# Linear attention and a mixture feed-forward block on 8 cores: the transposes of keys and queries between the output halves, another order at the passage to the output loop and in the first two chunks

## Chip, cores and metric

One Trainium2 chip, 8 cores, one program on all of them. The metric is the device time of the slowest core in microseconds.

## What is computed

Layer 1 is linear attention with a quadratic feature map over 4 sequences of 4096 tokens, then a residual and a layer norm; layer 2 is a feed-forward network, whose expert is chosen for each sequence by a small router on the sequence's last row, then again a residual and a norm. Cut to what matters:

```python
q = (x @ Wq.T).reshape(B, T, 16, 16); k = (x @ Wk.T).reshape(B, T, 16, 16)
v = (x @ Wv.T).reshape(B, T, 16, 64)
qf, kf = _feature_map(q), _feature_map(k)      # norm over 16, then the outer product with itself / 4
def step(state, xs):                            # by chunks, causal
    att = where(mask, einsum('bhik,bhjk->bhij', qb, kb), 0)
    o = einsum('bhij,bhjv->bhiv', att, vb) + einsum('bhik,bhkv->bhiv', qb, state)
    state = state + einsum('bhck,bhcv->bhkv', kb, vb)
z = einsum('bthk,bthk->bth', qf, cumsum(kf, axis=1))[..., None]
x = _layernorm(x + (o / (z + EPS_Z)).reshape(B, T, 1024) @ Wo.T)
sel = argmax(softmax(gelu(x[:, -1] @ Wp1 + bp1) @ Wp2 + bp2))      # one expert for each sequence
h = gelu(x @ W1[sel] + b1[sel])
x = _layernorm(x + 0.3 * ((h @ W2[sel] + b2[sel]) @ Wo2 + bo))
```

## The kernel before

Two cores share a sequence; each owns one half of its tokens, 16 chunks of 128. There are no transfers between cores: a core computes the state of the other half as well, and scales it by 0 or 1.

Every engine has its instruction order written out by hand, and named semaphores join them. A `wait_ge` holds everything behind it on its engine. There are three stages.

**State pass** (chunks `ci` 0 to 31: 16 of the other half, then 16 own). TensorE makes for each chunk the keys product (`qk`, L393; for own chunks queries as well), two halves of the values (`values`, L428) and adds the chunk into the state in PSUM (`state`, L443 and L446). ScalarE squares the keys (`squares`, L727), copies values to SBUF (L736), takes the standard deviation (`deviations`, L742), copies keys away (`keep`, L748) and for own chunks writes out the running state (`prefix`, L764 and L765). VectorE sums the variance (`var`, L989), scales (`scale`: reciprocal L997, product L999, then the gamma product L1004) and makes the features (`key_features`, the large multiply at L1031). The product of chunk n waits on TensorE until chunk n - 2 is scaled, as two PSUM banks take turns. GpSimd loads the x tiles (L208), six of them in turn.

**Output loop** (own chunks `i` 0 to 15). On TensorE, in order: `output(i, 0)` and `output(i, 1)`, each of transposed queries times the running state (L526), the remainder of it (L530), and masked scores times values (L537); `kq(i + 2)`, seven transposes of keys and queries (L487, L489, L490); `scores(i + 1, u)` (L507); `wo(i - 1, w)` (L555); `oT(i)` (L545); `qfT(i + 1, half)` (L497). ScalarE copies the transposes out (`kq` L803, `qfT` L809, `oT` L828), squares the scores (L822) and applies the norm. VectorE divides (L1130 to L1134), adds the residual (L1144), makes the features of later queries (L1031) and the norm's statistics. GpSimd, in order: two masks (L248), two weight gathers (L252, L258 or L290; from turn 5 on), two masks, `even_odd(i + 3)` (L241), which lays out the queries that `kq` transposes. `kq(i)` waits for `even_odd(i)`. All transposes go through two PSUM banks in the order `T_ORDER`, where `kq(i + 2)` already stands ahead of `oT(i)`, so that list is not touched.

**Feed-forward**: 4 stretches of 512 tokens, L676, L701 and L713, with TensorE at work without a pause.

What follows is the code that the diff touches.

## Time and profile before

| what | us |
|---|---|
| median of 3 runs | 663.58 |
| lowest and highest of them | 661.35 and 695.68 |
| the profiled execution's own time | 659.16 |
| its span on the slowest core, core 1 | 657.3 |
| spans of the 8 cores | 650.4 to 657.3 |
| TensorE busy in core 1 | 605.4 (92%) |
| VectorE, ScalarE, GpSimd busy | 331.9, 304.2, 159.4 |

The profile is one execution. Times in its rows are microseconds from the start of the span of core 1, a row's last bracket is the idle time of the engine before it and what ended that. PE is TensorE's matmuls, PEld its weight loads, DVE VectorE, ACT ScalarE, POOL GpSimd, SP the queue that issues loads. Ends of matmuls are modelled. The granted clock is the share of full speed (2.4 GHz) that TensorE had. In the span of 657.3 us the state pass takes up to about 213, the output loop to about 369, the feed-forward half the rest.

### The profile page before, as it was taken

The numbers are of one execution on the slowest core, as the hardware profiler recorded it, in microseconds if no ns is written. First come the engines' busy times: TensorE is split into PE (matmuls) and PEld (weight loads), VectorE is DVE, ScalarE is ACT, GpSimd is POOL, SyncE is SP. The second block draws the span as 40 slices with busy tenths as digits, with TensorE's granted clock in tenths as the row PEclk, the third lists the DMA queues.
The fourth block names the chain that finished last, engine by engine and source line by source line (L and its number), as shares of the span: only waits on it lengthen the run. The fifth ranks groups of instructions, "written<-read, shape, count | busy, mean of one in ns | idle before, by whom it ended". The sixth has DMA issues, their size and how long they took to land.

```text
span 657.3 us, 12606 instructions; the slowest of 8 cores (650.4 to 657.3 us)
## 1 busy us (share of the span) xinstructions
PE 605.4 (92%) x4283; PEld 312.2 (47%) x4283; DVE 331.9 (50%) x754; ACT 304.2 (46%) x485; POOL 159.4 (24%) x210
## 2 busy tenths in 40 slices
PE   0789999999998899899898999999999999999994
PEld 0345555455544565555555444444444444444442
DVE  5087886789888656867876510061004300350016
ACT  0133333555666647677877455125313531353123
POOL 4000010322112323457756403231002200130000
PEclk9999999999999688899989999999999999999998
DMA  8953367332300201199946893011301121020003
GB/s 133 153 118 53 51 90 130 49 50 34 49 1 32 98 2 33 34 183 190 190 100 114 150 170 64 1 55 42 65 1 63 66 25 40 33 96 1 1 0 160
DMA packets 33293, 48.03 MB, mean 73 GB/s; under 512 B 19648, under 2 KB 19664, under 8 KB 32848
## 3 DMA queue, kind: packets, MB, share of 16 engines
q0 software_dynamic: 9136, 23.09, 22.7%
q1 hardware_dynamic: 24096, 24.15, 13.7%
q8 instruction: 36, 0.59, 0.4%
q14 instruction: 25, 0.20, 0.1%
HBM read 57.71 MB, written 8.39 MB: 101 GB/s over the span
## 4 chain that ended last, share of the span: by engine, by line
PE 79%; DVE 5%; ACT 5%; issue 3%; DVEq 3%; DMA 3%; POOL 0%; ACTq 0%; POOLq 0%
PE p L676 17%; PE p L701 17%; PE p L428 13%; PE p L713 8%; PE p L393 6%; PE p L555 6%; DMA wproj<-xo 3%; PE p L443 2%; ACT qfT L809 2%; PE p L507 2%; DVEq L998 1%; PE p L537 1%; ACT att L822 1%; PE p L526 1%; PE p L497 1%
## 5 line engine op out<-in xcount | busy, mean ns | idle before, releaser
L676 PE MATMUL p<-x1T,wproj 128*128 128x512 bf16 x512 | 111.5, 379 | 0.0
L701 PE MATMUL p<-wo_h,pre 128*128 128x512 bf16 x512 | 111.2, 379 | 0.0
L428 PE MATMUL p<-wproj 128*128 128x512 bf16 x480 | 108.7, 379 | 0.0
L1253 DVE SCALAR_TENSOR_TENSOR xr<-p,feat 128x1024 f32<-128x1024 f32 x8 | 9.8, 1224 | 190.9 <-PE p L713 190.9
L701 PEld LDWEIGHTS p<-wo_h,pre 128*128 128x128 bf16 x512 | 50.1, 98 | 60.4
L676 PEld LDWEIGHTS p<-x1T,wproj 128*128 128x128 bf16 x512 | 49.9, 98 | 60.8 <-issue 1.1
L428 PEld LDWEIGHTS p<-wproj 128*128 128x128 bf16 x480 | 46.8, 98 | 53.6
L248 POOL TENSOR_SCALAR_AFFINE_SELECT att<-att 128x512 bf16<-128x512 bf16 x64 | 51.9, 835 | 66.7 <-ACT att L822 66.6
L910 ACT ACTIVATE wo_h<-p,cf 128x512 bf16<-128x512 f32 x64 | 42.7, 687 | 47.7 <-PE p L676 47.7
L736 ACT CAST vx<-p 128x512 bf16<-128x512 f32 x64 | 37.6, 590 | 51.7 <-PE p L428 50.2
L1031 DVE TENSOR_TENSOR feat<-xn 128x2048 bf16<-128x2048 bf16 x47 | 60.7, 1291 | 0.8 <-issue 0.8
L919 ACT ACTIVATE xn<-p,cf 128x512 bf16<-128x512 f32 x32 | 22.0, 687 | 84.1 <-PE p L701 84.1
L319 POOL TENSOR_TENSOR feat<-vx,wproj 128x1024 f32<-128x1024 bf16 x8 | 17.1, 2138 | 165.4 <-DVE st L1271 136.1
L713 PE MATMUL p<-xn 128*128 128x512 bf16 x256 | 55.9, 379 | 0.0
L393 PE MATMUL p<-wproj 128*128 128x256 bf16 (+1 forms) x256 | 48.0, 331 | 4.2 <-DVE att L999 4.2
L713 PEld LDWEIGHTS p<-xn 128*128 128x128 bf16 x256 | 25.0, 98 | 30.2
L822 ACT ACTIVATE att<-p 128x512 bf16<-128x512 f32 x64 | 35.3, 613 | 2.4 <-PE p L507 2.4
L809 ACT COPY qfT<-p 128x1024 bf16<-128x1024 bf16 x32 | 32.9, 1029 | 6.8 <-PE p L497 6.6
L555 PE MATMUL p<-wo_h,oT 128*128 128x512 bf16 x128 | 34.6, 420 | 0.1
L932 ACT ACTIVATE qfT<-xr,st 128x1024 f32<-128x1024 f32 (+1 forms) x16 | 19.4, 1214 | 30.7 <-DVE st L1238 30.7
L393 PEld LDWEIGHTS p<-wproj 128*128 128x128 bf16 x256 | 23.1, 99 | 21.7 <-issue 5.2
L989 DVE TENSOR_REDUCE st<-att 128x16 f32<-128x256 f32 (+1 forms) x32 | 17.6, 551 | 25.5 <-ACT att L727 21.9
(189 smaller groups left out, 791.6 us busy)
## 6 DMA issues: line engine op xcount, KB each, us to landing
xr<-xres SPq DMA_DIRECT2D x16, 512.0 KB, 5.6
out<-qfT SPq DMA_DIRECT2D x15, 512.0 KB, 2.6
wproj<-xo POOLq DMA_DIRECT2D x16, 256.0 KB, 5.6
wproj<-xw POOLq DMA_DIRECT2D x16, 256.0 KB, 3.9
wproj<-wv POOLq DMA_DIRECT2D x4, 512.0 KB, 19.2
wo_h<-wo POOLq DMA_DIRECT2D x1, 2048.0 KB, 18.7
xn<-wo POOLq DMA_DIRECT2D x2, 1024.0 KB, 16.9
pre<-wk SPq DMA_DIRECT2D x4, 256.0 KB, 4.8
```

Source lines behind the costliest of these rows:

```text
L248: eng.affine_select(a4, a4, pattern=[[0, 4], [1, 128]], compare_op=ALU.is_ge, fill=0.0, base=0, channel_multiplier=-1).then_inc(s["mask"], 1)
L393: ins = eng.matmul(qkb[n % 2][:, c0:512], x[:, 128 * k:128 * (k + 1)], wqk3[:, k, c0:512], start=(k == 0), stop=(k == 7))
L428: ins = eng.matmul(vb[n % 3], x[:, 128 * k:128 * (k + 1)], wv3[:, k, 512 * w:512 * (w + 1)], start=(k == 0), stop=(k == 7))
L555: ins = eng.matmul(pp[n % 2][:, 512 * w:512 * (w + 1)], OT[i % 2][:, 128 * k:128 * (k + 1)], WO[:, 1024 * k + 512 * w:1024 * k + 512 * (w ...
L676: ins = eng.matmul(g, W1E[:, 2048 * k + 128 * ft:2048 * k + 128 * (ft + 1)], x1t3[:, k, :], start=(k == 0), stop=(k == 7))
L701: ins = eng.matmul(g, W2E[:, 1024 * f + 128 * dt:1024 * f + 128 * (dt + 1)], HSB[:, 512 * f:512 * (f + 1)], start=(f == 0), stop=(f == 15))
L713: ins = eng.matmul(pp[n % 2][:, 512 * w:512 * (w + 1)], RT[:, 512 * k + 128 * tc:512 * k + 128 * (tc + 1)], WO2[:, 1024 * k + 512 * w:1024 ...
L736: eng.copy(v3[:, 8 * w:8 * (w + 1), 0:64], vb[n % 3].rearrange("p (h c) -> p h c", c=64)).then_inc(s["v"], 1)
L809: eng.copy(QFT[:, 2048 * (i % 2) + 1024 * half:2048 * (i % 2) + 1024 * (half + 1)], t).then_inc(s["t"], 1)
L822: eng.activation(att[i % 2][:, 512 * u:512 * (u + 1)], sb[n % 2], AF.Square, scale=0.25).then_inc(s["s"], 1)
L910: eng.activation(HSB[:, 512 * ft:512 * (ft + 1)], g, AF.Gelu, bias=CF[:, C_B1 + ft:C_B1 + ft + 1]).then_inc(s["g"], 1)
L1031: return eng.tensor_tensor(dst.rearrange("p (h d i) -> p h d i", d=8, i=16), window(x, 0, [[24, 16], [0, 8], [1, 16]]), window(x, 0, [[24, ...
```

## The change

Three edits of order; no instruction is added or taken away, and no tile moves.

- In the output loop `kq(i + 2)` for `i` from 1 to 13 is issued between the two halves of the output on TensorE. ScalarE's order there stays.
- At the passage: on TensorE `kq(0)` comes ahead of the values of the last chunk, `scores(0, 0)` ahead of `state(30)`, `state(31)` behind all four scores. On ScalarE `kq(0)`, a value copy, `scores(0, 0)` and the other value copy come ahead of `prefix(15)`, and `keep(30)` goes behind `router(0)`.
- At the start: on ScalarE `deviations(0)` and `squares(1)` come ahead of the value copies of chunk 0; on VectorE the features of chunk 0 come behind the scaling of chunk 1. For this `key_features` is split into `key_shift` and the rest.

```diff
--- before.py
+++ after.py
@@ -614,21 +614,21 @@
 
 
 
+            eng.wait_ge(s["v"], 4 * NO - 2)
+            kq(0)
             values(2 * NO - 1, 0)
+            eng.wait_ge(s["cr"], 2 * NO)
+            scores(0, 0)
             state(2 * NO - 2)
             values(2 * NO - 1, 1)
-            eng.wait_ge(s["v"], 4 * NO - 2)
-            kq(0)
             eng.wait_ge(s["v"], 4 * NO - 1)
             qfT(0, 0)
-            eng.wait_ge(s["cr"], 2 * NO)
-            scores(0, 0)
             eng.wait_ge(s["v"], 4 * NO)
             scores(0, 1)
-            state(2 * NO - 1)
             qfT(0, 1)
             scores(0, 2)
             scores(0, 3)
+            state(2 * NO - 1)
             router(0)
             eng.wait_ge(s["cr"], 2 * NO + 1)
             eng.wait_ge(s["wo"], 16)
@@ -636,9 +636,9 @@
                 output(i, 0)
                 if i == 0:
                     kq(1)
+                elif i + 2 < NO:
+                    kq(i + 2)
                 output(i, 1)
-                if i > 0 and i + 2 < NO:
-                    kq(i + 2)
                 if i + 1 < NO:
                     scores(i + 1, 0)
                     scores(i + 1, 1)
@@ -726,15 +726,14 @@
                     eng.wait_ge(s["var"], q_n(ci - 1) + 1)
                 eng.activation(sqb[:, c0:512], qkb[n % 2][:, c0:512], AF.Square).then_inc(s["sq"], 1)
 
-            def values(ci):
-                for w in range(2):
-                    n = 2 * ci + w
-                    eng.wait_ge(s["v_ps"], n + 1)
-                    if w == 0 and ci >= NO:
-                        eng.wait_ge(s["st_ps"], ci - NO + 1)
-                    v3 = vx[ci % NO].rearrange("p (h c) -> p h c", c=VW)
-                    eng.copy(v3[:, 8 * w:8 * (w + 1), 0:64],
-                             vb[n % 3].rearrange("p (h c) -> p h c", c=64)).then_inc(s["v"], 1)
+            def values(ci, w):
+                n = 2 * ci + w
+                eng.wait_ge(s["v_ps"], n + 1)
+                if w == 0 and ci >= NO:
+                    eng.wait_ge(s["st_ps"], ci - NO + 1)
+                v3 = vx[ci % NO].rearrange("p (h c) -> p h c", c=VW)
+                eng.copy(v3[:, 8 * w:8 * (w + 1), 0:64],
+                         vb[n % 3].rearrange("p (h c) -> p h c", c=64)).then_inc(s["v"], 1)
 
             def deviations(ci):
                 c0 = 256 if ci < NO else 0
@@ -766,21 +765,21 @@
 
             eng.wait_ge(s["setup"], 1)
             squares(0)
-            values(0)
             deviations(0)
             squares(1)
+            values(0, 0)
+            values(0, 1)
             deviations(1)
-            for ci in range(1, 2 * NO):
+            for ci in range(1, 2 * NO - 1):
                 if ci == NO + 1:
                     prefix(0)
-                if ci + 1 < 2 * NO:
-                    squares(ci + 1)
+                squares(ci + 1)
                 if ci > NO + 1:
                     prefix(ci - NO - 1)
-                values(ci)
-                if ci + 1 < 2 * NO:
-                    deviations(ci + 1)
-                if ci > NO and ci + 1 < 2 * NO:
+                values(ci, 0)
+                values(ci, 1)
+                deviations(ci + 1)
+                if ci > NO:
                     keep(ci - 1)
                 if ci + 1 == LAST:
 
@@ -859,16 +858,19 @@
                 else:
                     eng.copy(rtf[:, 200:208], t[:, 0:8]).then_inc(s["t"], 1)
 
+            prefix(NO - 2)
+            kq(0)
+            values(2 * NO - 1, 0)
+            scores(0, 0)
+            values(2 * NO - 1, 1)
             prefix(NO - 1)
-            keep(2 * NO - 2)
-            kq(0)
             qfT(0, 0)
-            scores(0, 0)
             scores(0, 1)
             qfT(0, 1)
             scores(0, 2)
             scores(0, 3)
             router(0)
+            keep(2 * NO - 2)
             for i in range(NO):
                 if i == 0:
                     kq(1)
@@ -1032,20 +1034,23 @@
                                          window(x, 0, [[24, 16], [0, 8], [1, 16]]),
                                          window(x, 0, [[24, 16], [1, 8], [1, 16]]), ALU.mult)
 
-            def key_features(ci):
+            def key_shift(ci):
                 k3 = kx[ci % 2].rearrange("p (g f) -> p g f", f=24)[:, :, 0:16]
                 if ci >= NO + 2:
                     eng.wait_ge(s["kc"], ci - NO - 1)
                 shift(k3, 128, 256, 512)
                 if ci >= NO:
                     shift(xn[ci - NO][:, 0:256].rearrange("p (g f) -> p g f", f=16), 128, 0, 256)
+
+            def key_features(ci):
                 wrap(kx[ci % 2])
                 if ci >= 2:
                     eng.wait_ge(s["st_ps"], ci - 1)
                 small_features(kf[ci % 2][:, 2048:2176], kx[ci % 2])
                 main_features(kf[ci % 2][:, 0:2048], kx[ci % 2]).then_inc(s["kf"], 1)
                 if ci == 2 * NO - 1:
-                    eng.tensor_copy(xn[NO - 1][:, 256:512].rearrange("p (g f) -> p g f", f=16), k3)
+                    eng.tensor_copy(xn[NO - 1][:, 256:512].rearrange("p (g f) -> p g f", f=16),
+                                    kx[ci % 2].rearrange("p (g f) -> p g f", f=24)[:, :, 0:16])
 
             def query_wrap(i):
 
@@ -1071,8 +1076,12 @@
                 if ci == 0:
                     eng.wait_ge(s["gb"], 2 * 16)
                 if ci >= 1 and ci != LAST + 1:
+                    key_shift(ci - 1)
+                if ci > 1 and ci != LAST + 1:
                     key_features(ci - 1)
                 scale(q_n(ci), 128, c0, 512)
+                if ci == 1:
+                    key_features(0)
                 if ci == 3:
                     eng.wait_ge(s["cst"], 5 * 16)
                     eng.tensor_scalar(CF[:, C_OMM:C_OMM + 1], CF[:, C_M:C_M + 1], -1.0, 1.0, ALU.mult, ALU.add)
@@ -1084,6 +1093,7 @@
                 if ci == LAST:
 
                     var(LAST + 1, 1, 0, 256, sql)
+                    key_shift(LAST)
                     key_features(LAST)
                     scale(LAST + 1, 1, 0, 256)
                 if ci == LAST + 1:
@@ -1098,6 +1108,7 @@
                     query_features(0)
                 if ci == NO + 6:
                     query_wrap(1)
+            key_shift(2 * NO - 1)
             key_features(2 * NO - 1)
             eng.wait_ge(s["st_ps"], 2 * NO - 1)
             query_small(1)
```

## Rows read from the trace of the kernel before

**Rows 1.** The page's fourth part, the chain that ended last, by line.

```profile
PE p L676 17%; PE p L701 17%; PE p L428 13%; PE p L713 8%; PE p L393 6%; PE p L555 6%; DMA wproj<-xo 3%; PE p L443 2%; ACT qfT L809 2%; PE p L507 2%; DVEq L998 1%; PE p L537 1%; ACT att L822 1%; PE p L526 1%; PE p L497 1%
```

**Rows 2.** The waits: engine and line, releaser, us in total, times, longest.

```profile
ACT kq L803 <- PE p L490: 25.0, 14, 3.4
...
PE p L526 <- ACT qfT L809: 7.4, 9, 1.1
```

**Rows 3.** Timeline of the start: start, length, engine, line, operation, count, idle before.

```profile
30.22 0.42 DVE L989 TENSOR_REDUCE st<-att 128x16 f32<-128x256 f32 x1 [18.21 <-ACT att L727]
...
32.40 0.32 ACT L742 ACTIVATE tmp<-st,cf 128x16 f32<-128x16 f32 x1
...
32.82 0.25 DVE L997 RECIPROCAL tmp<-tmp 128x16 f32<-128x16 f32 x1 [2.18 <-ACT tmp L742]
...
33.90 1.04 PE L393 MATMUL p<-wproj 128*128 128x256 bf16 x8
34.30 0.42 DVE L989 TENSOR_REDUCE st<-att 128x16 f32<-128x256 f32 x1 [0.21 <-issue]
...
37.70 1.03 PE L393 MATMUL p<-wproj 128*128 128x256 bf16 x8 [2.77 <-DVE att L999]
...
42.86 1.05 PE L393 MATMUL p<-wproj 128*128 128x256 bf16 x8
```

**Rows 4.** DMA issues from 6.35 to 6.9 us: count, KB, median us to landing.

```profile
wproj<-xo POOLq DMA_DIRECT2D x2, 256.0 KB, 25.4
```

**Rows 5.** Timeline of the passage, and busy time with granted clock of 214 to 216.

```profile
204.20 0.59 ACT L736 CAST vx<-p 128x512 bf16<-128x512 f32 x1 [0.93 <-PE p L428]
...
212.90 0.69 PE L507 MATMUL p<-kq 32*128 32x256 bf16 x4 [2.48 <-ACT kq L803]
...
213.52 1.06 PE L443 MATMUL p<-vx,feat 128*128 128x65 bf16 x16
...
215.19 1.16 DVE L1111 SCALAR_TENSOR_TENSOR x1T<-x1T,cf,p 128x910 f32<-128x910 f32 x1 [2.77 <-PE p L446]
...
214.00:216.00 2.00, 2.00 (x31) 1.48 (x31) 0.81 (x1) 0.68 (x3) 1.22 (x2) 0.50 0.00 0
```

**Rows 6.** Timeline of a late turn of the output loop, chunk 8.

```profile
301.19 0.42 PE L526 MATMUL p<-pre,qfT 128*128 128x65 bf16 x8 [0.70 <-ACT qfT L809]
301.33 0.52 POOL L241 COPY xn<-xn 128x128 bf16<-128x128 bf16 x2
...
302.06 0.27 PE L487 MATMUL p<-ident,xn 128*128 128x128 bf16 x2
...
302.54 0.39 PE L507 MATMUL p<-kq 32*128 32x256 bf16 x4
...
303.56 1.09 ACT L822 ACTIVATE att<-p 128x512 bf16<-128x512 f32 x2
...
304.22 1.29 DVE L1031 TENSOR_TENSOR feat<-xn 128x2048 bf16<-128x2048 bf16 x1
304.29 2.30 POOL L248 TENSOR_SCALAR_AFFINE_SELECT att<-att 128x512 bf16<-128x512 bf16 x2 [2.44 <-ACT att L822]
```

**Rows 7.** GpSimd's timeline: first masks behind the first and last of eight turns.

```profile
286.88 2.12 POOL L248 TENSOR_SCALAR_AFFINE_SELECT att<-att 128x512 bf16<-128x512 bf16 x2 [2.97 <-ACT att L822]
...
349.81 2.34 POOL L248 TENSOR_SCALAR_AFFINE_SELECT att<-att 128x512 bf16<-128x512 bf16 x2 [2.43 <-ACT att L822]
```

**Rows 8.** Timeline of early turns, chunks 4 and 5.

```profile
262.60 0.52 POOL L241 COPY xn<-xn 128x128 bf16<-128x128 bf16 x2
...
264.51 0.42 PE L526 MATMUL p<-pre,qfT 128*128 128x65 bf16 x8 [0.99 <-ACT qfT L809]
...
266.16 1.90 PE L555 MATMUL p<-wo_h,xn 128*128 128x512 bf16 x8
...
273.72 0.41 PE L526 MATMUL p<-pre,qfT 128*128 128x65 bf16 x8 [1.32 <-DVE xr L1144]
...
275.76 3.08 PE L555 MATMUL p<-wo_h,oT 128*128 128x512 bf16 x8
```

## Prediction

> **What bounds the kernel now.** The table gives the span of core 1, the slowest; every row here is its own. The chain of work that ended last [rows 1] is mostly TensorE, and its largest lines (L676, L701) are the feed-forward half, which the change does not touch; what can move is the time before that starts. So I went to the waits [rows 2]: in the output loop TensorE stands 7.4 us ahead of the transposed-query products (L526) for ScalarE's copy of the queries (L809), and ScalarE stands 25.0 us, 14 times, ahead of its copy of keys and queries (L803) for TensorE's transposes (L490). Then I read the timelines of the three places that the change touches: the start, the passage from the state pass to the output loop, and turns of that loop, late ones and early ones. In each the reader is to see which engine is late for which.
>
> **Part 1, the start.** ScalarE now does deviations(0) and squares(1) ahead of the value copies of chunk 0, and VectorE puts the features of chunk 0 behind scale(1). In the trace [rows 3] the first variance is summed from 30.22 for 0.42 us, so at 30.64; deviations(0) runs only at 32.40, behind the two copies; VectorE's reciprocal follows at 32.82, the second variance at 34.30, and TensorE's keys product of chunk 3, which needs chunk 1 scaled, starts at 37.70 after 2.77 us idle. New, with the old distances: deviations(0) at 30.75, reciprocal at 31.2 (0.42 behind), second variance at 32.7 (1.48 behind), its deviations at 33.15, its reciprocal at 33.6, its scaling by 34.4 (0.8 behind the reciprocal, an estimate: about half of the 1.48, which hold the scaling and the gamma product). TensorE reaches the product at about 34.85, when the one before it (33.90, 1.04 us) ends, and waits for nothing: 37.70 - 34.85 = 2.85 us. squares(1) pushes the copy that the next values product waits for by some 0.1 us, and nothing covers it. Behind it: the next keys product stood at 42.86, closed up behind TensorE's own work; 2.85 earlier that is 40.0, and the scaling of chunk 2, one VectorE round of some 5.6 us behind 34.4, comes at 40.0 too. The features of chunk 0 (1.3 us) end before 37, and state(0) wants them at 39.2: TensorE's values products cover them. The x tile of chunk 3 must have landed: its issue and the one before it have a median of 25.4 us [rows 4]; from 6.4 that is 31.8, 3.0 us in time. I take **-2.8 us**, bounds -2.85 and 0 (tile or VectorE late).
>
> **Part 2, the passage.** Before, kq(0) comes behind values(31,1), TensorE stands 2.48 us ahead of the scores, and state(31) starts at 213.52; its sixteen matmuls take 1.06 us at a granted clock of 0.50, which is the 1.2 GHz level; VectorE's L1111 follows at 215.19, and behind it the first output [rows 5]. New, one by one, with TensorE's and ScalarE's lengths as they are in this stretch (eight values matmuls 1.7, prefix 1.5, copy of values 0.5, of transposes 0.9, a score square 0.6): the values of chunk 30 are copied at 204.20 + 0.59, so kq(0) from 204.9, then values(31,0) to 207.1; ScalarE copies kq(0) behind prefix(14), to 207.5; scores(0,0) at 207.6, state(30) to 208.6, values(31,1) to 210.35. ScalarE's copy of those values now stands ahead of prefix(15): copy 210.5, prefix 211.0, qfT(0,0) 212.4, scores(0,1) 213.3 to 213.9. scores(0,3) on TensorE waits for that buffer, and state(31) is queued behind it: 214.2 instead of 213.52. At full clock it is some 0.5 shorter, and ends at about 215.1 instead of 214.92. So the wait of 2.48 becomes one of 0.5 and one of 1.8, and the output starts 0.2 later; if the clock falls a little later than before, the first products give that back. keep(30), 0.4 us, lands where ScalarE is idle behind router(0); with no such hole it would cost 0.4. I take **0**; bounds -1.5 (the clock does not fall) and +0.7 (state(31) at half clock as well). The Trainium skill says (TensorE: Matmul & The Clock Gate, What's actually happening) that the throttled state is the default and activity releases it; by that, two shorter stands could keep the clock up, which is the -1.5.
>
> **Part 3, the loop.** For chunks 1 to 13 the seven transposes kq(i+2) move from behind output(i,1) to ahead of it; nothing is added. In chunk 8 [rows 6] output(8,1) starts at 301.19 after 0.70 us idle, kq at 302.06 and the next scores at 302.54. The transposes (0.48) would fit the hole. But they also need GpSimd's even_odd (L241), queued behind the masks, and it ends at 301.33 + 0.52 = 301.85: in the old place 0.2 us early, in the new one TensorE waits for it. Then kq runs 302.0 to 302.48, output(8,1) takes 0.87 more (302.06 - 301.19), scores at 303.35, ScalarE's at 303.9 (an estimated 0.5 behind TensorE's; its key copy is out of the way by then), the mask at 304.6 (0.73 behind, as 304.29 - 303.56) against 304.29. Queued behind the waiting transposes are output(8,1), the scores and the wo products; VectorE's divide waits for the first, GpSimd's masks for the second. From its first mask to the next even_odd GpSimd runs without a pause, two gathers among it, so its round closes on itself: idle 2.75 (304.6 - 301.85) instead of 2.44. Eight turns are so, chunks 6 to 13; the idle ahead of their first masks is 2.97 in the first, 2.43 in the last [rows 7], and 21.1 in all; eight times 2.75 is 22.0: **+0.9**. Chunks 1 to 5 have no gathers. In chunk 4 even_odd is done at 263.12 and TensorE stands 0.99 us to 264.51 [rows 8]: kq fits in full, and TensorE's scores come 0.48 earlier; ScalarE's come 0.9 earlier, as its key copy is out of the way too. In chunk 5 the hole of 1.32 ends by VectorE's residual (L1144), so again 0.5 for TensorE. Chunks 1 to 3 have holes of at most 0.3. The lead of GpSimd's first mask at the first gather turn: **-1.1**. One of the eight turns has a slow stretch of TensorE in which GpSimd waits anyway, **-0.2**. In all **-0.4**; the bounds are rivals A and B.
>
> **The sum.** -2.8 + 0 - 0.4 = -3.2 us on a profiled execution of 659.16 (its span is 657.3): 656.0. The runs shown have a median of 663.58 and a lowest of 661.35, 4.4 and 2.2 above the profiled one; with the middle, 3.3, added the forecast is **659.3 us**. That is no measurable change: 2%, 13 us, is what a measurement here can tell.
>
> **The rivals.**
> *A: waiting for GpSimd makes the loop slower, through the clock.* A stand of 1.32 us ahead of L526 in chunk 5 is followed by half clock, where eight wo matmuls take 3.08 us instead of 1.90 [rows 8]; one of 0.70 in chunk 8 is not. In the new order TensorE would stand 1.0 to 1.45 us a turn for even_odd. If the clock falls in six late chunks, that is 1.2 each, of which some 0.2 is absorbed: +6, 662.0, slower than the 659.16 before. It decides from four such falls on (4 x 1.0 against the 3.2 gained). For it: the stands are longer than now. Against it: a stand of 0.99 in chunk 4 had no fall, so a fall is not sure. Chance 0.17, time 665.3.
> *B: GpSimd's round gets shorter.* Its first mask pair takes 2.30 us where VectorE's feature multiply (L1031, 304.22) starts with it [rows 6]; alone a pair takes some 1.2. In the new order I put the multiply 3.45 us behind the end of even_odd and the second mask 3.35: nearly equal. If the mask wins, the round is 1.1 shorter, and TensorE's own 0.70 of idle bounds the gain: about 0.6 a turn over seven, -4. Chance 0.2, time 655.3. The Trainium skill (SBUF — State Buffer, SBUF: two separate sides) calls the port pair of VectorE and GpSimd an exclusive lock whose loser blocks for the whole instruction; that is this mechanism.
> *C: the start gives nothing*, because a tile is late on another core or VectorE's later weight centring binds whatever comes ahead. Against it: in my sum both engines enter that stretch earlier. Chance 0.13, time 659.3 + 2.8 = 662.1.
> The forecast itself has 0.5.
>
> **The numbers.** The forecast alone spans 656 to 662.5. I leave out the outer half of A and the tail of B: 654 to 664.5. Faster by over 2% (below 650.3) needs B, part 2's best bound and more: 0.04. Slower by over 2% (above 676.9) needs a clock that stays down: 0.02. Within: 0.94.
>
> **What would show it.** Step 1: no idle ahead of chunk 3's L393 and the first output product some 3 us earlier. Step 2: state(31) behind the scores, and 1.8 us of idle ahead of the last of them. Step 3: TensorE idle ahead of L487, ended by GpSimd's L241, of 1.0 to 1.4 us in chunks 7 to 13, and none ahead of L526; ScalarE's wait ahead of L803 mostly gone; GpSimd's idle ahead of the first mask near 2.75. If even_odd comes earlier than that, or if ScalarE's copies still bind L526, part 3 is wrong.

## The result, and the profile after

The kernel after takes 667.51 us (median of four runs, 667.18 to 669.41), beside 662.47 us for the kernel before in the same comparison. The ratio is 1.0109, with a 95% interval of 1.0066 to 1.0152: some 7 us slower, where I had written 3.2 us faster and a range that ended at 664.5. That is less than the 2% that I had called measurable, but the interval leaves out 1. In some executions the cores of one die run at a lower granted clock and the time is longer (695.68 us among those before); ratios leave such executions out, and of experiment 1, whose profiled execution is one, the stretches are read on cores 4 to 7 alone. The profiled execution took 667.18 us, against 659.16 before; its spans are 659.1 to 665.2 us, and core 2 is now the slowest.

To see where the time went I took the same marks from both traces on all eight cores: the first product of L416 (TensorE's first value products), the keys product of chunk 31, the first output product (L526) of chunks 0, 2, 6 and 14, and the first product of the feed-forward. The mean of the cores between them, in us:

| stretch | before | after | difference |
|---|---|---|---|
| state pass, L416 to the last keys product | 167.6 | 163.9 | -3.7 |
| passage, to the first output | 17.7 | 18.9 | +1.2 |
| chunks 0 and 1 | 24.8 | 25.4 | +0.6 |
| chunks 2 to 5 | 39.9 | 42.1 | +2.2 |
| chunks 6 to 13 | 70.4 | 78.4 | +8.0 |
| chunks 14 and 15, to the feed-forward | 14.9 | 14.9 | 0 |
| feed-forward | 288.4 | 288.7 | +0.3 |

They add up to +8.6, and the mean span grew from 653.1 to 661.8. The ratio, of the slowest cores' times, is not bound to show the same sum. So the start gave what it promised and more, and the loop, which I had at -0.4, took 10.8. Every rise but one is explained below; the 0.6 of chunks 0 and 1 I leave, since that stretch is partly at half clock and moves by as much between the kernels with the old loop (24.8 to 26.4).

The chain that ended last, by line, of the page after:

```profile
PE p L676 17%; PE p L701 17%; PE p L713 8%; PE p L428 6%; PE p L555 4%; DVEq L1000 3%; DMA wproj<-xo 3%; DVEq L1019 2%; POOL att L248 2%; PE p L393 2%; DVE att L1006 2%; DVE att L1001 2%; PE p L537 1%; PE p L526 1%; DVE xn L1020 1%
```

Beside [rows 1], GpSimd's mask (L248) has entered the list with 2%, and ScalarE's L809 and L822 are no longer among its lines. The waits of core 2, columns as in [rows 2], say what took their place:

```profile
POOL att L248 <- ACT att L821: 72.9, 23, 7.3
...
ACT kq L802 <- PE p L537: 26.1, 13, 3.4
...
PE p L487 <- POOL xn L241: 10.3, 10, 1.5
...
PE p L526 <- ACT qfT L808: 1.9, 2, 1.0
```

TensorE's wait ahead of L526 for ScalarE's copy went from 7.4 (core 1) to 1.9 (core 2; 1.3 on core 1) as foretold, and a new one of 10.3 stands ahead of the transposes (L487), ended by even_odd. The row to notice is ScalarE's: its wait ahead of the key copy (L803 before, L802 now) is as long as before, 26.1, but its releaser changed from L490, the transposes, to **L537, the last products of output(i,1)**. The key tile has two buffers, and `kq` on ScalarE waits in the code until output(i,1) has read the old one: `eng.wait_ge(s["p_ps"], p_o(i - 2, 1) + 1)`. Before, output(i,1) was always done by then. I had read past that line.

Two late turns, timeline of core 2 after:

```profile
292.38 0.52 POOL L241 COPY xn<-xn 128x128 bf16<-128x128 bf16 x2
...
293.05 0.27 PE L487 MATMUL p<-ident,xn 128*128 128x128 bf16 x2 [1.36 <-POOL xn L241]
...
293.43 0.42 PE L526 MATMUL p<-pre,qfT 128*128 128x65 bf16 x8
...
294.36 0.40 PE L507 MATMUL p<-kq 32*128 32x256 bf16 x4
294.52 0.91 ACT L802 COPY kq<-p 128x896 bf16<-128x896 bf16 x1 [2.17 <-PE p L537]
...
295.33 1.09 ACT L821 ACTIVATE att<-p 128x512 bf16<-128x512 f32 x2
...
296.06 2.34 POOL L248 TENSOR_SCALAR_AFFINE_SELECT att<-att 128x512 bf16<-128x512 bf16 x2 [3.16 <-ACT att L821]
...
296.63 1.28 DVE L1033 TENSOR_TENSOR feat<-xn 128x2048 bf16<-128x2048 bf16 x1
...
298.56 0.97 POOL L252 DMA_INDIRECT wproj<-W,idx  x1 [0.16 <-issue]
...
302.62 0.27 PE L487 MATMUL p<-ident,xn 128*128 128x128 bf16 x2 [1.52 <-POOL xn L241]
...
303.07 0.64 PE L526 MATMUL p<-pre,qfT 128*128 128x65 bf16 x8
...
304.69 0.91 ACT L802 COPY kq<-p 128x896 bf16<-128x896 bf16 x1 [2.57 <-PE p L537]
...
306.22 2.34 POOL L248 TENSOR_SCALAR_AFFINE_SELECT att<-att 128x512 bf16<-128x512 bf16 x2 [3.74 <-ACT att L821]
```

Read the first seven rows as one chain. GpSimd ends even_odd at 292.90; TensorE, idle for 1.36, transposes at 293.05, makes output(7,1), and the scores at 294.36. ScalarE can copy the keys only once output(7,1) is done, at 294.52, so the square of the scores waits behind that copy until 295.33, and GpSimd's mask starts at 296.06 after 3.16 idle. This chain closes the round: mask, gather, gather, mask, even_odd, transposes, output, key copy, scores, mask. In the next turn TensorE's stand of 1.52 is followed by half clock (eight L526 products take 0.64 instead of 0.42), and GpSimd's idle is 3.74.

An early pair of places, and the clock in one of them (windows of busy time; the value ahead of the last two is the granted clock):

```profile
240.27 0.27 PE L487 MATMUL p<-ident,xn 128*128 128x128 bf16 x2 [0.75 <-ACT rtf L851]
...
271.41 0.27 PE L487 MATMUL p<-ident,xn 128*128 128x128 bf16 x2 [1.32 <-POOL xn L241]
```

```profile
274.00:276.00 2.00, 1.67 (x7) 0.58 (x5) 1.59 (x5) 1.90 (x3) 0.46 (x1) 0.50 0.03 8
```

In chunk 2 the transposes wait 0.75 for ScalarE's router copy (L851), which has to empty the PSUM bank that they are next in; in chunk 5 they wait 1.32 for even_odd, and the clock is at 0.50, the 1.2 GHz level, behind it. In the traces after, the wo products behind this stand are slow on all eight cores; in those before on four.

The passage, core 2 after:

```profile
201.37 0.27 PE L487 MATMUL p<-ident,xn 128*128 128x128 bf16 x2 [0.41 <-POOL xn L241]
...
207.65 0.37 PE L507 MATMUL p<-kq 32*128 32x256 bf16 x2 [0.38 <-ACT vx L735]
...
210.44 0.37 PE L507 MATMUL p<-kq 32*128 32x256 bf16 x2 [1.55 <-ACT att L821]
210.78 1.04 PE L443 MATMUL p<-vx,feat 128*128 128x65 bf16 x16
...
213.95 0.60 PE L526 MATMUL p<-pre,qfT 128*128 128x65 bf16 x8 [1.25 <-DVE x1T L1122]
```

The one stand of 2.48 [rows 5] became 0.38 and 1.55, close to the 0.5 and 1.8 that I had; but kq(0) waits 0.41 for even_odd(0), and counted from the keys product of chunk 31, state(31) starts at 15.96 instead of 14.71 (mean of the cores). It takes 1.04 at half clock here, and 0.68 at full clock on five of the cores, core 1 among them, where it took 1.06 before. From its last product (L446) to the first output pass 1.79 us on this core, and 1.78 to 1.82 on every core of both kernels.

The start, on core 1, the core of [rows 3]:

```profile
30.68 1.91 PE L393 MATMUL p<-wproj 128*128 128x256 bf16 x16
...
36.90 1.03 PE L393 MATMUL p<-wproj 128*128 128x256 bf16 x8
```

The two keys products of chunks 2 and 3 now run as one group, with no idle between them. The next one, chunk 4, starts 7.95 us behind TensorE's first value products at 28.95; before, it was 42.86 - 32.17 = 10.69 behind them. That is 2.74 gained.

### The profile page after: what moved, and what is told of

It is laid out like the page before. It is cut to its first block, busy times and chain, and to the rows that moved or that the text cites. A ratio compares the mean times of both kernels' runs of the same rounds, so it can differ in the third digit from the quotient of the medians.

```text
span 665.2 us, 12539 instructions; the slowest of 8 cores (659.1 to 665.2 us)
## 1 busy us (share of the span) xinstructions
PE 604.5 (91%) x4216; PEld 314.7 (47%) x4283; DVE 336.6 (51%) x754; ACT 305.6 (46%) x485; POOL 161.3 (24%) x210
## 4 chain that ended last, share of the span: by engine, by line
PE 63%; DVE 11%; DVEq 7%; issue 7%; POOL 4%; ACT 4%; DMA 3%; ACTq 0%; POOLq 0%
PE p L676 17%; PE p L701 17%; PE p L713 8%; PE p L428 6%; PE p L555 4%; DVEq L1000 3%; DMA wproj<-xo 3%; DVEq L1019 2%; POOL att L248 2%; PE p L393 2%; DVE att L1006 2%; DVE att L1001 2%; PE p L537 1%; PE p L526 1%; DVE xn L1020 1%
## 5 line engine op out<-in xcount | busy, mean ns | idle before, releaser
L428 PE MATMUL p<-wproj 128*128 128x512 bf16 x461 | 106.7, 379 | 1.1 <-issue 0.2
L248 POOL TENSOR_SCALAR_AFFINE_SELECT att<-att 128x512 bf16<-128x512 bf16 x64 | 54.1, 870 | 73.7 <-ACT att L821 72.9
L393 PE MATMUL p<-wproj 128*128 128x256 bf16 (+1 forms) x250 | 46.2, 326 | 2.3 <-DVE att L1001 1.7
L555 PE MATMUL p<-wo_h,xn 128*128 128x512 bf16 x120 | 31.1, 405 | 1.9 <-issue 1.8
L555 PE MATMUL p<-wo_h,oT 128*128 128x512 bf16 x119 | 30.7, 402 | 2.0 <-issue 1.8
```

The lines of the kernel that those rows point to most:

```text
L248: eng.affine_select(a4, a4, pattern=[[0, 4], [1, 128]], compare_op=ALU.is_ge, fill=0.0, base=0, channel_multiplier=-1).then_inc(s["mask"], 1)
L393: ins = eng.matmul(qkb[n % 2][:, c0:512], x[:, 128 * k:128 * (k + 1)], wqk3[:, k, c0:512], start=(k == 0), stop=(k == 7))
L428: ins = eng.matmul(vb[n % 3], x[:, 128 * k:128 * (k + 1)], wv3[:, k, 512 * w:512 * (w + 1)], start=(k == 0), stop=(k == 7))
L555: ins = eng.matmul(pp[n % 2][:, 512 * w:512 * (w + 1)], OT[i % 2][:, 128 * k:128 * (k + 1)], WO[:, 1024 * k + 512 * w:1024 * k + 512 * (w ...
```

## The experiments

Two theories stood against each other for the loop. **Theory R, the round**: kq ahead of output(i,1) ties GpSimd's even_odd, output(i,1) and the key copy into one chain, and that round is longer. **Theory C, the clock** (rival A of the prediction): the stands ahead of L487 let the clock fall, and the falls are the loss. First the parts were taken apart. The stretches below are means of the eight cores of one profiled execution of each kernel. The falls are groups of wo products (L555) per core, in chunks 6 and later, that ran mostly at half clock; by the record of the granted clock it fell 2.8 times a core in the kernel after and 2.5 times with the third buffer, in the other kernels as often as the column says. Rows named neither "before" nor "alone" start from the kernel after, and each ratio is against the kernel before as run beside that kernel.

| kernel | passage | chunks 2-5 | 6-13 | whole loop | falls | ratio, 95% interval |
|---|---|---|---|---|---|---|
| before | 17.7 | 39.9 | 70.4 | 149.9 | 0.5 | 1 |
| after | 18.9 | 42.1 | 78.4 | 160.7 | 2.4 | 1.0109 [1.0066, 1.0152] |
| loop edit alone | 17.6 | 42.4 | 77.8 | 159.9 | 2.1 | 1.0111 [1.0084, 1.0138] |
| third key buffer | 18.9 | 41.4 | 76.8 | 158.4 | 2.4 | 1.0062 [1.0035, 1.0089] |
| stand filled | 19.0 | 41.0 | 77.4 | 159.2 | 0.4 | 1.0133 [1.0055, 1.0212] |
| even_odd first | 18.9 | 41.5 | 70.8 | 152.9 | 0.9 | 1.0021 [0.9983, 1.0059] |
| even_odd first, third buffer | 18.9 | 42.1 | 70.9 | 153.3 | 1.0 | 0.9996 [0.9950, 1.0043] |
| before, even_odd first | 17.6 | 39.6 | 73.5 | 153.0 | 1.0 | 1.0035 [0.9999, 1.0071] |
| before, early turns alone | 17.6 | 41.9 | 70.1 | 152.3 | 0.5 | 1.0056 [1.0006, 1.0106] |
| start edit alone, second time | 17.6 | 40.1 | 70.1 | 151.7 | 0.4 | 0.9938 [0.9892, 0.9984] |

**1. The loop edit undone** (start and passage kept).

```diff
                 output(i, 0)
                 if i == 0:
                     kq(1)
-                elif i + 2 < NO:
-                    kq(i + 2)
                 output(i, 1)
+                if i > 0 and i + 2 < NO:
+                    kq(i + 2)
```

> The changed kernel with kq(i + 2) put back behind output(i, 1); start and passage stay as changed. Theory T1 (ScalarE's copy of kq(i + 2) waits for output(i, 1), because the kq tile has two buffers, so the loop's round grew; all of the loss is in the loop): the output loop (first L526 to first L676) falls from 161 to about 150 us, and the time is 2.5 us below the kernel before, about 660. Rival T0 (the start and the passage are themselves part of the loss, or their gain is lost again later): 662 or more.

658.55 us, ratio 0.9958 [0.9914, 1.0003]. On cores 4 to 7 the state pass is 163.7 and the passage 19.0, as in the kernel after, and the loop takes 149.6, the 150 that was expected. The loop edit is the loss. By the stretches start and passage together are a gain of some 2.5; the ratio's interval, which reaches 1.0003, just does not confirm it.

**2. The loop edit alone**, the reverse, on the kernel before.

> The kernel before with the loop edit alone. T1: the output loop takes about 161 us instead of 150, the time is about 673, 10 to 11 us above the kernel before. T0: the loss needs the new passage order as well; then less than 6 us above.

667.49 us, ratio 1.0111. State pass 168.0, passage 17.6, loop 159.9. The whole loss of the change is here, and the new passage has no part in the loop's. The loop is as expected; the time, for which I had written 673, is not: the mean span grew by 9.8 (653.1 to 662.9), the slowest core's only by 7.8 (657.3 to 665.1).

**3. A third key buffer** in the kernel after, so that ScalarE's key copy need not wait for output(i,1).

```diff
-                if i >= 2:
-                    eng.wait_ge(s["p_ps"], p_o(i - 2, 1) + 1)
-                eng.copy(KQ[:, 896 * (i % 2):896 * (i % 2 + 1)], t[:, 0:896])
+                if i >= 3:
+                    eng.wait_ge(s["p_ps"], p_o(i - 3, 1) + 1)
+                eng.copy(kqb[i % 3], t[:, 0:896])
```

> The changed kernel with three buffers for the kq tile instead of two (the third in space that is free by then), so ScalarE's copy of kq(i + 2) waits for output(i - 1, 1) alone. T1: GpSimd's idle ahead of the first masks of the eight gather turns falls from 26.6 us to about 22 (2.75 each), the loop is 5 to 8 us shorter than in the changed kernel, the time about 661. Rival T2 (the copy's wait costs nothing; TensorE's stand for even_odd and the clock that falls behind it are the whole loss): idle stays at 26, time within 1.5 us of the changed kernel's 667.5.

663.8 us, ratio 1.0062: the first link is real, about 2.3 of the loop's 10.8 us. I had expected 5 to 8 of them back, and GpSimd's idle down to 22 in the eight turns; it went from 26.6 to 24.6. Two of its late turns (core 2; here its code lines are one higher than in the kernel after):

```profile
293.26 1.22 POOL L249 TENSOR_SCALAR_AFFINE_SELECT att<-att 128x512 bf16<-128x512 bf16 x2 [3.17 <-ACT att L822]
...
294.64 1.83 POOL L253 DMA_INDIRECT wproj<-W,idx  x1 [0.15 <-issue]
...
300.89 0.27 PE L488 MATMUL p<-ident,xn 128*128 128x128 bf16 x2 [0.65 <-POOL xn L242]
...
301.59 0.91 ACT L803 COPY kq<-p 128x896 bf16<-128x896 bf16 x1 [1.03 <-PE p L491]
...
302.21 0.40 PE L508 MATMUL p<-kq 32*128 32x256 bf16 x4
...
302.75 1.08 ACT L822 ACTIVATE att<-p 128x512 bf16<-128x512 f32 x2 [0.26 <-PE p L508]
...
303.48 1.22 POOL L249 TENSOR_SCALAR_AFFINE_SELECT att<-att 128x512 bf16<-128x512 bf16 x2 [2.73 <-ACT att L822]
304.11 1.74 DVE L1034 TENSOR_TENSOR feat<-xn 128x2048 bf16<-128x2048 bf16 x1
```

In the second of them ScalarE's key copy waits for the transposes alone, the scores' square comes 0.54 behind TensorE's scores (302.75 - 302.21; 0.97 in the kernel after), and GpSimd's idle is 2.73, against the 2.75 that I had worked out without the key copy. In the first, and in about half of the turns of this core, it is 3.17: there output(i,1) waits for VectorE's residual as well (0.28 ahead of the L527 at 291.07). Of the 64 turns, eight on each of eight cores, 27 have 2.73 to 2.75, and the mean is 3.08. The mask pair takes 1.22 and no longer 2.34, and yet the round is only 0.33 shorter (9.53 for 9.86): now the first gather takes 1.83. Grouped by line, GpSimd from 286 to 346, this kernel and then the kernel after:

```profile
L249 POOL TENSOR_SCALAR_AFFINE_SELECT att<-att 128x512 bf16<-128x512 bf16 x24 | 15.8, 683 | 20.7 <-ACT att L822 20.1 <-issue 0.6
L253 POOL DMA_INDIRECT wproj<-W,idx x6 | 8.3, 1387 | 1.4 <-issue 1.4
```

```profile
L248 POOL TENSOR_SCALAR_AFFINE_SELECT att<-att 128x512 bf16<-128x512 bf16 x25 | 22.0, 906 | 23.6 <-ACT att L821 23.5
L252 POOL DMA_INDIRECT wproj<-W,idx x6 | 5.7, 956 | 1.4 <-issue 1.4
```

The mean mask fell from 906 to 683 ns and the mean gather of that line rose from 956 to 1387. In a round, mean of the eight cores, the masks gave 0.89 us and the gathers took 0.66. VectorE's large multiply holds up the GpSimd instruction that comes up while it runs: 55 gathers that met it took 1.83 to 1.91, the 89 others 1.23 at most. It is held up in its turn where it starts beside a mask that is already running, which makes it 1.74 long here; in the seven turns in which it met a gather alone it took 1.28. The Trainium skill (SBUF — State Buffer, SBUF: two separate sides) says that a VectorE operation with two SBUF inputs and a GpSimd operation that reads SBUF take their shared ports as an exclusive lock and that the loser waits for the whole instruction; the traces agree for the mask (a pair takes 2.34 instead of 1.22), and show an indirect gather's issue held up in the same way.

**4. even_odd ahead of the gathers**, in the kernel after, so that the transposes find their input ready. This takes away the other link of the round.

```diff
                 masks(i + 1, 0)
+                if i + 3 < NO:
+                    even_odd(i + 3)

                 gathers(i)
                 masks(i + 1, 2)
-                if i + 3 < NO:
-                    even_odd(i + 3)
```

> The changed kernel with GpSimd's even_odd(i + 3) ahead of the gathers instead of behind the second masks; two kq buffers as before. T1 and T2: TensorE no longer stands ahead of L487 (11.8 us in the changed kernel), the transposes fill the hole ahead of output(i, 1), the loop is 147 to 149 us, the clock falls less, the time 656 to 659. Rival T3 (the copy's wait alone costs, whatever GpSimd does): the loop stays above 156 us, the time above 664.

660.28 us, ratio 1.0021. Chunks 6 to 13 take 70.8 and not 78.4, the waits ahead of the transposes in the whole loop 3.1 and not 11.8. A late turn (core 1):

```profile
301.00 0.27 PE L487 MATMUL p<-ident,xn 128*128 128x128 bf16 x2
...
302.03 0.42 PE L526 MATMUL p<-pre,qfT 128*128 128x65 bf16 x8 [0.47 <-ACT qfT L808]
...
303.12 0.91 ACT L802 COPY kq<-p 128x896 bf16<-128x896 bf16 x1 [1.24 <-PE p L537]
...
304.65 2.35 POOL L248 TENSOR_SCALAR_AFFINE_SELECT att<-att 128x512 bf16<-128x512 bf16 x2 [2.24 <-ACT att L821]
```

The transposes run in the hole ahead of L526, of which 0.47 is left; this is what the change does when nothing else holds them. The key copy still waits for L537 here, and it does no harm: without the wait for even_odd, output(i,1) is early. This is the experiment that decides for theory R: the wait of TensorE for GpSimd is the necessary link, and the key copy lengthens it. It fell short of what was expected, though (a loop of 147 to 149, a time of 656 to 659): the early turns keep their loss, and the late ones come back to the 70.4 of before and not below it.

**5. Both**, even_odd first and the third buffer.

> The changed kernel with both remedies: even_odd(i + 3) ahead of the gathers, and three kq buffers. T1 (two holds, one on each side of the transposes: even_odd ahead of them, the key copy behind them): with both gone ScalarE stands some 0.5 us a turn ahead of the scores instead of 1.2 ahead of the key copy; late turns take 8.1 to 8.4 us instead of 8.6, the loop 147 to 150 us, the time 655 to 658. Rival T3 (with even_odd first the key copy is no longer late, another chain binds, VectorE's norm factors or TensorE itself): no shorter than with even_odd first alone, 660.

659.77 us, ratio 0.9996; chunks 6 to 13 at 70.9. Once TensorE does not wait for even_odd, the buffer adds nothing: the rival, T3, was right, and the expected loop of 147 to 150 did not come (153.3).

**6. The control for 4: even_odd first in the kernel before.**

> The kernel before with one change: GpSimd lays out the queries (even_odd) ahead of the two gathers and the second mask pair instead of behind them. The key transposes stay behind the output's second half, where even_odd is already done 0.2 us early. It is the control for the version with the new order and even_odd first, which took what before takes. If the loop's bound before is the round of ScalarE and GpSimd and even_odd first takes nothing from it, the loop stays near 150 us and the time at 660.9 (ratio 1.00, within 0.3%). If even_odd first is itself worth something, the loop is 2 us or more shorter, and then the new order of TensorE alone still costs 2 to 3 us.

663.39 us, ratio 1.0035; chunks 6 to 13 take 73.5, 3.1 more than before. So even_odd first costs something by itself in the old order, and the new order of TensorE, given an early even_odd, is worth 2.7 us in the late turns (70.8 against 73.5); in the time, with the early turns' loss in it, the two intervals overlap. I had expected 150 for the loop or a gain. The traces say where the 3 us lie. From the end of GpSimd's second mask pair to the next first mask pass 2.96 us before and 2.97 here (mean of seven rounds on eight cores). Before, even_odd's 0.52 lay inside that stretch; here it stands ahead of the second mask pair and lengthens the round, from 8.81 to 9.19, and GpSimd's idle ahead of masks is 3.0 a round instead of 2.6. What keeps that stretch at its length stays open.

**7. The stand filled**: the kernel after, with twenty products thrown away ahead of the transposes kq(6) to kq(15), in the bank that these write next. The output is the same, TensorE stands for less time.

```diff
+                if 6 <= i:
+                    tf = tuse("kq", i)
+                    for _ in range(20):
+                        eng.matmul(tf[:, 0:128], ident[:], ident[:], start=True, stop=True)
                 t = tuse("kq", i).bitcast(BF16)
```

> The changed kernel with 20 matmuls of 128 columns, whose result is thrown away, ahead of kq(i) for chunks 6 to 15, in the PSUM bank that kq then writes: TensorE works where it stood for even_odd. If the clock that falls behind the stand is part of the loss (T2): half-clock wo products in the late turns go from 2.4 a core to near none, GpSimd's idle ahead of its first masks becomes even, 3.1 to 3.2 (25.3 for the eight), and the time drops by 2 to 3 us to 665, no more, since the round itself stays. If the clock is only a witness: the time stays at 667.5 or rises.

Theory C on trial. Timeline and one window of core 2:

```profile
298.95 1.28 PE L484 MATMUL p<-ident 128*128 128x128 bf16 x20
...
300.59 0.27 PE L491 MATMUL p<-ident,xn 128*128 128x128 bf16 x2 [0.36 <-POOL xn L241]
...
303.61 2.35 POOL L248 TENSOR_SCALAR_AFFINE_SELECT att<-att 128x512 bf16<-128x512 bf16 x2 [3.16 <-ACT att L825]
```

```profile
302.00:304.00 2.00, 2.00 (x13) 0.84 (x13) 1.53 (x5) 1.89 (x3) 0.39 (x1) 1.00 1.02 135
```

The falls went from 2.4 a core to 0.4, the window behind the transposes is at full clock, and GpSimd's idle is 3.16 here, as in the turn of the kernel after in which the clock did not fall. The loop is 1.5 us shorter (159.2) and no more, and the ratio, 1.0133 [1.0055, 1.0212], shows no gain in time, where I had expected 2 to 3 us. Theory C is true as a small addition and false as the cause.

**8. The early turns alone**: the kernel before with the new order in chunks 1 to 5.

```diff
+                elif i <= 5:
+                    kq(i + 2)
                 output(i, 1)
-                if i > 0 and i + 2 < NO:
+                if i > 5 and i + 2 < NO:
                     kq(i + 2)
```

> The kernel before, with the key transposes ahead of the output's second half in chunks 1 to 5 alone, the turns without gathers; start, passage and chunks 6 to 13 as before. The prediction on record took 1.1 us off the loop for these turns (the hole ahead of L526 is filled). What the trace after shows instead: in chunk 2 the transposes wait 0.75 us for ScalarE's router copy (L851) out of the same PSUM bank, in chunk 5 1.32 us for even_odd, which ends there behind output(5,0), with half clock behind it on 7 of 8 cores. If that is the cause of the 2.3 us that chunks 2 to 5 take more, this kernel has them at 41.5 to 42.1 us (before 39.9), chunks 6 to 13 at 70.4 as before, the loop near 152 and the time 1 to 2 us longer: ratio 1.002 to 1.003. If the early turns only suffer from what the late order does, or from the new passage, they stay at 39.9 or less and the ratio is 0.998 to 1.000.

Chunks 2 to 5 take 41.9 (39.9 before), inside what was expected, chunks 6 to 13 stay at 70.1, and the loop is 152.3; the ratio is 1.0056 [1.0006, 1.0106], more than the 1.002 to 1.003 expected, with the interval reaching down to it. The two stands on core 1:

```profile
240.99 0.27 PE L487 MATMUL p<-ident,xn 128*128 128x128 bf16 x2 [0.75 <-ACT rtf L854]
...
271.42 0.27 PE L487 MATMUL p<-ident,xn 128*128 128x128 bf16 x2 [1.32 <-POOL xn L241]
```

They are the same as in the kernel after, so the early loss has its own cause, in these turns; how much of it each stand has, and the half clock behind the second, was not separated. The even_odd-first kernels keep it (41.5 and 42.1): no gathers stand ahead of even_odd in these turns, and in chunk 5 of the first of them the transposes still stand 1.19 us (core 1), now for VectorE's small features (L1026), which they also read.

**9. The start edit alone**, twice.

> The kernel before with the start edit alone; passage and loop as before. T1: the keys product of chunk 31 begins some 3.7 us earlier behind the first values product (164 instead of 167.6 us on the mean of the cores), the passage is back at 17.7 us, the loop at 150; time 3 to 4 us below the kernel before, 657, and 1 us below the kernel with the loop edit undone, because that one still has the passage, 1.2 us longer. Rival T0 (the start's gain is lost in the slowest core's luck with its loads): no different from before, 661.

Four runs from 652.43 to 665.73 give no ratio; state pass 163.9, passage 17.6, loop 151.0. The second time there were twelve:

> The start edit alone once more, in enough rounds for an interval. The start's gain measured in the state pass is 3.6 us (163.93 against 167.57 on the mean of the cores), the passage and the loop as before: 657.2 against 660.9, ratio 0.9945. If the other side is right, that cores wait less at the start but the slowest core does not gain, the ratio is 0.998 or more.

660.4 us (median), ratio 0.9938 [0.9892, 0.9984], close to the 0.9945 expected: state pass 163.8 against 167.6. It has the lowest ratio of the study and is the only kernel whose interval lies below 1.

**10. Combinations.** The start edit, even_odd first, the loop edit and the third buffer with the old passage:

> Start edit and loop edit with both remedies, and the passage as before. T1: 1.2 us below the kernel with both remedies and the changed passage: about 655, below both kernels of the study. T3: 657 to 659.

658.63 us, ratio 0.9982 [0.9951, 1.0012]; passage 17.4, loop 154.0. And the start edit with even_odd first in the old loop:

> The kernel before with the start edit and even_odd first; old passage, old place of the key transposes. If gains add: the start's 3.7 us less in the state pass, the loop near 150, so 657.2 to 658, ratio 0.995. If the loop gives the start's gain back (through where the clock falls), 660 to 661.

659.63 us, ratio 0.9975 [0.9944, 1.0007]; loop 153.6. Both give the start's 3.7 us back in the loop (+4.1 and +3.6), the one most of all in chunks 2 to 5 (41.5), the other in chunks 6 to 13 (73.8). For the first I had expected about 655, or 657 to 659 if the third buffer gave nothing, which is what came. An order with old early turns and new late ones was not tried; my estimate from the table is 39.9 and 70.8, no better than the start edit alone.

## Why the prediction was wrong, step by step

**What bounds the kernel.** Right as far as it went: the feed-forward is unchanged, and all that moved lies ahead of it.

**Part 1, the start, -2.8.** Right on core 1: 2.74 of the 2.85 that I worked out, the tile in time, state(0) not late. It was larger on five other cores (about -4.3), where the same stand had a second price. Core 0 of the kernel before:

```profile
33.16 1.75 PE L393 MATMUL p<-wproj 128*128 128x256 bf16 x8 [2.77 <-DVE att L999]
```

Eight products take 1.75 there and 1.03 on core 1 [rows 3] behind an equal stand: on core 0 the clock fell behind it, at 33.32. In the state pass of the kernel after, without the stand, the clock stays up on all cores. I had read one core only, which hid this. Rival C, that the start gives nothing, is out.

**Part 2, the passage, 0.** It took 1.2. The two stands came as worked out. The term that failed is the start of state(31), which I had 0.7 later and which is 1.25 later (mean of the cores); 0.41 of that is the wait of kq(0) for even_odd(0), a releaser that I did not look up, when I let it start from 204.9. That state(31) is "at full clock some 0.5 shorter" was right for core 1, which loses 0.7 in the passage. It was no gain on the mean of the cores, as some cores had it at full clock before too, and three have it at half clock now. The bound of +0.7 named half clock without the wait, and was passed; the other bound, -1.5 because the clock does not fall, came on no core: on all eight it fell ahead of the first output.

**Part 3, the loop, -0.4.** This is where the prediction fell. Its late chain holds link by link up to the scores: from the end of even_odd, kq at +0.15, the scores at +1.50 in the text and +1.46 in the trace, TensorE's stand 1.36 and 1.52 where I gave 1.0 to 1.4. The step that failed is "ScalarE's at 303.9 (...; **its key copy is out of the way by then**)": the key copy waits for output(i,1), which is now behind the transposes, so ScalarE's scores come at +2.43 and not +2.05, and the mask at +3.16 and not +2.75. Experiment 3 shows that term: without the wait the idle is 2.73 wherever nothing else holds output(i,1). Eight turns, mean of the cores:

| GpSimd's idle ahead of the first mask | us a turn |
|---|---|
| before (20.2 / 8) | 2.52 |
| my chain | 2.75 |
| with the key copy, at full clock | 3.16 |
| with the falls of the clock, as measured (26.6 / 8) | 3.32 |

That is +0.80 a turn, 6.4 in all, where I had +0.9 in all. The key copy, which I had at nothing, has 0.41 of it, 3.3 in eight turns. The chain itself has 0.23 a turn, 1.8 in all and not 0.9: I had set it against the 21.1 of core 1 alone, while the mean of the cores is 20.2. The falls of the clock have 0.16, 1.3 in all. A whole round of GpSimd grew by 1.05, from 8.81 to 9.86: its idle ahead of masks by 0.87 and its instructions by 0.18, of which the masks have 0.14, and the eight turns by 8.0. Taking the key copy's wait away returned only 1.6 of these 8.0 (76.8 instead of 78.4), as VectorE's residual and the gathers then held the round. The term that I priced too low beside it is therefore the other link, TensorE's wait for even_odd: with it gone, in experiment 4, 7.6 of the 8.0 came back.

**The early turns, -1.1**, turned into +2.2. The sentence "kq fits in full" was drawn from chunk 4, and chunk 5 has "again 0.5"; for chunk 5 I took the releaser of the stand ahead of L526, VectorE's residual, for the only one, and did not ask when even_odd ends there. It ends behind output(5,0), with a stand of 1.32 and half clock in its wake. Chunks 1 to 3 I let pass as small holes without asking for the PSUM bank of the transposes, which the router's copy holds in chunk 2. The lead of 0.9 for ScalarE rested on the same sentence on the key copy, and fell with it.

**The rivals.** A had the right sign and nearly the right time in its first line (slower, through TensorE's stands), and the wrong weight inside: the clock fell behind such stands, 2.4 times a core in late turns against 0.5, but filling them returned 1.5 us of 10.8. Its price of 1.0 us a fall was too high where GpSimd's round sets the turn: 1.5 us for two falls fewer a core is 0.75. B's gain did not come: the multiply met the masks as before (2.34 a pair, 2.20 before), and with the third buffer, where it mostly missed them, it met the gather.

**The time.** Of the mean span the parts give -3.7 + 1.2 + 10.8 + 0.3; the range ended at 664.5 because no rival had the loop above +6, and because I left out the outer half of A, whose own time, 665.3, lies beyond it.

## What to carry to other kernels

When a step is moved ahead of another on one engine, list all that waits for the step passed over, also on the other engines: a double buffer whose reader is passed is a wait that no row of the trace before shows where it was always met. A hole of 0.7 us can be filled only by work whose inputs are ready by its start; if the moved work waits for an engine whose own round it also releases, the round gets longer by everything in between. And where one engine's round sets the turn, look at what its instructions will meet at their new time, and read such a stand on more cores than one.

## What the runs showed of the hardware

The clock can fall behind short stands. In the loop of the kernel after, stands of 1.32 to 1.52 us were followed by half clock in some turns and not in others (1.36 us: none, 1.52 us: half clock, in two successive turns of core 2). With the stands filled with products down to 0.4 us, 0.4 falls a core were left of 2.4. A stand of 2.77 us at the start was followed by it on core 0 and not on core 1.

The issue of an indirect gather on GpSimd takes 0.97 us alone and 1.83 us when VectorE's multiply of 128 x 2048 with two SBUF operands runs as it comes up; a pair of masks takes 1.22 alone and 2.34 beside the multiply. The multiply keeps its 1.28 beside either, unless it starts beside a mask that is already running, when it takes up to 1.77. Here, moving the masks out of the multiply's way put the gather into it.
